# Cross-attention loop reordered: f32 scores in 32x64 tiles, row-tiled transposes, four column tiles for the values

## The edit

Keys and queries are kept as plain f32 instead of two fp32r parts. The scores are one f32 product per group of two heads, with 32 rows of contraction and 64 output rows (8 products per batch instead of 12). Probabilities are transposed in two row halves of 64 (16 transposes per batch instead of 8). The values get a 17th column of ones, so that the sum of the probabilities comes out of the product, and attend takes four column tiles of 32 (32 f32 products of 17 columns instead of 16 of 32). ScalarE no longer sums, VectorE no longer forms the low part of keys or queries, GpSimd masks the queries in one instruction. The rounds are reordered and probs and pT have two buffers.

```diff
-                act.activation(qT[0][:, :, g * GW:(g + 1) * GW], ps[:, 4:6, :], ACT.Copy, scale=float(XD) ** -0.5).then_inc(q_copied, 1)
+                act.activation(qT[:, :, g * GW:(g + 1) * GW], ps[:, 4:6, :], ACT.Copy, scale=float(XD) ** -0.5).then_inc(q_copied, 1)
...
-                dve.wait_ge(q_copied, g + 1)
-                cols = slice(g * GW, (g + 1) * GW)
-                nc.vector.scalar_tensor_tensor(out=qT[1][:, :, cols], in0=ps[:, 4:6, :], scalar=float(XD) ** -0.5,
-                                               in1=f32(qT[0][:, :, cols]), op0=ALU.mult, op1=ALU.subtract).then_inc(q_split, 1)
...
-            def mask_queries(n, u):
-                for dst, src in ((qh, qT[0]), (ql, qT[1])):
-                    for c in range(DC):
-                        last = nc.gpsimd.tensor_tensor(dst[:, u, c], f32(src[:, c, bass.ds(n * NQ, NQ)]).unsqueeze(1).broadcast_to([P, HH, NQ]),
-                                                       mask[:, :, :], ALU.mult)
+            def mask_queries(n, u, reused):
+                if reused:
+                    pool.wait_ge(s_mm, (n - 1) * RB)
+                heads = mask[:, :, :].unsqueeze(1).broadcast_to([P, DC, HH, NQ])
+                nc.gpsimd.tensor_tensor(q[:, u], qT[:, :, bass.ds(n * NQ, NQ)].unsqueeze(2).broadcast_to([P, DC, HH, NQ]),
+                                        heads, ALU.mult).then_inc(q_masked, 1)
...
-                    act.activation(kh[:, u, c, :], ps[:, 4 + c, 0:KP], ACT.Identity, bias=bk[:, c:c + 1]).then_inc(k_hi, 1)
+            def keys_out(n, u, c):
+                act.wait_ge(k_mm, n * DC + c + 1)
+                act.activation(k[:, u, c, :], ps[:, 4 + c, 0:NK], ACT.Identity, bias=bk[:, c:c + 1]).then_inc(k_ready, 1)
...
-                    act.activation(probs[:, r, 0:NK], ps[:, r, 0:NK], ACT.Exp, bias=nmax[:, u, r:r + 1],
-                                   accum_out=rsum[:, u, r:r + 1]).then_inc(exp_done, 1)
+                    act.activation(probs[:, u, r, 0:NK], ps[:, r, 0:NK], ACT.Exp, bias=nmax[:, u, r:r + 1]).then_inc(exp_done, 1)
...
-                    for m, (i, j) in enumerate(THREE):
-                        for half in range(2):
-                            heads = slice(half * ROWS, (half + 1) * ROWS)
-                            last = nc.tensor.matmul(ps[:, 2 * c + half, 0:KP], q2[i][heads, u, c].rearrange("p h n -> p (h n)"),
-                                                    k2[j][heads, u, c, :], start=m == 0, stop=m == 2)
+                    pe.wait_ge(k_ready, n * DC + c + 1)
+                    if reused:
+                        pe.wait_ge(exp_done, (n - 1) * RB + 2 * c + 2)
+                    for g in range(4):
+                        dims, rows = slice(g * NQ, (g + 1) * NQ), slice(g % 2 * ROWS, g % 2 * ROWS + ROWS)
+                        last = nc.tensor.matmul(ps[rows, 2 * c + g // 2, 0:NK], q[dims, u, c].rearrange("p h n -> p (h n)"),
+                                                k[dims, u, c, :], start=True, stop=True)
...
-                    for r in range(RB):
-                        last = nc.tensor.transpose(ps[:, 4 + kb, r * P:(r + 1) * P], probs[:, r, kb * P:(kb + 1) * P], ident[:, :])
+                    for r in range(RB):
                         for half in range(2):
+                            rows, cols = slice(half * ROWS, (half + 1) * ROWS), (kb * RB + r) * ROWS
+                            last = nc.tensor.transpose(ps[:, 4 + half, cols:cols + ROWS], probs[rows, u, r, kb * P:(kb + 1) * P], ident[rows, rows])
...
-                        for pair in range(2):
-                            rows = slice(pair * ROWS, (pair + 1) * ROWS)
-                            last = nc.tensor.matmul(ps[rows, 7, r * PW:(r + 1) * PW], pT[:, kb, r * P + pair * ROWS:r * P + (pair + 1) * ROWS],
-                                                    v[:, u, kb, r * RW + pair * PW:r * RW + (pair + 1) * PW], start=kb == 0, stop=kb == 1)
+                        for h in range(4):
+                            rows, cols = slice(h * NQ, (h + 1) * NQ), (kb * RB + r) * ROWS + h % 2 * NQ
+                            last = nc.tensor.matmul(ps[rows, 7, r * VW:(r + 1) * VW], pT[:, u, h // 2, cols:cols + NQ],
+                                                    v[:, slot, kb, r * 4 + h, :], start=kb == 0, stop=kb == 1)
...
             def one(it, b, more, before):
                 n, u = it * BT + b, b % 2
                 if more >= 2:
-                    keys(n + 2, u, True)
+                    scores(n + 2, u, True)
+                if more >= 1:
+                    turn_probs(n + 1, 1 - u, more >= 2, False, True)
...
-                attend(n, u)
-                if more >= 2:
-
-                    pe.wait_ge(v_ready, n + 2)
-                    values(n + 2, u)
-                if more >= 1:
-                    turn_probs(n + 1, more >= 2)
-                if more >= 2:
-                    scores(n + 2, u)
+                attend(n, u, b)
+                if more >= 3:
+                    keys(n + 3, 1 - u, True, True)
+                    values(n + 3, 1 - u, True)
```

More of the change, by code:

```diff
@@ L101, in program @@
             with ExitStack() as cross:
-                qT = [cross.enter_context(nc.sbuf_tensor(f"qT_{x}", [P, DC, T], F32R)) for x in ("hi", "lo")]
+                qT = cross.enter_context(nc.sbuf_tensor("qT", [P, DC, T], F32))
                 first = CrossFirst(nc, t, cross)
@@ L173, in __init__ @@
         self.mask8 = sb("mask8", [P, 8, NQ])
-        self.mask = sb("mask", [P, 4, NQ])
+        self.mask4 = sb("mask4", [P, 4, NQ])
+        self.mask = sb("mask", [P, 2, NQ])
         self.ones = sb("ones_cross", [P, 1])
@@ L289, in phase_queries @@
         ints_ready, ints_turned, ints_copied = sem("ints_ready"), sem("ints_turned"), sem("ints_copied")
-        q_mm, q_ready, q_turned, q_copied, q_split = (sem(n) for n in (
-            "q_mm", "q_ready", "q_turned", "q_copied", "q_split"))
+        q_mm, q_ready, q_turned, q_copied = (sem(n) for n in ("q_mm", "q_ready", "q_turned", "q_copied"))
         vlast_mm, vlast_ready, vlast_stored = sem("vlast_mm"), sem("vlast_ready"), sem("vlast_stored")
@@ L498, in phase_cross @@
 def phase_cross(nc, t, X, wpT_h, wpT_l, mv, ps, qT, ident, vlast_dram, first):
-    HH = XH // 4
+    HH = 2
     ROWS = P // 2
-    PW = RW // 2
+    VW = XD + 1
     ctx = ExitStack()
@@ L515, in phase_cross @@
         cl = sb("cl", [P, 2, DC, KP], F32R)
[L516 to L522, removed]
+        k = sb("k", [P, 2, DC, NK])
+        q = sb("q_masked", [P, 2, DC, HH, NQ])
+        v = sb("v", [P, BT, 2, XH, VW])
+        vl = sb("vl", [P, BT, RB, VW])
+        last_part = sb("last_part", [P, 2, RB, VW])
         otile = sb("otile", [P, D])
@@ L548, in phase_cross @@
         CREDIT = 2
-        AHEAD = 3
+        AHEAD = 4
+        PADS = 4
         def rounds(eng, one):
@@ L564, in last_values @@
             def last_values(batch, b):
-                for pair in range(2):
-                    rows = vlast_dram[batch].rearrange("a (r s d) -> (a r) s d", r=RB, s=2)[:, pair, :].partition_broadcast(ROWS)
-                    sp.dma_start(vl[pair * ROWS:(pair + 1) * ROWS, b], rows).then_inc(vl_loaded[b], 16)
+                for h in range(4):
+                    rows = vlast_dram[batch].rearrange("a (r s d) -> (a r) s d", r=RB, s=4)[:, h, :].partition_broadcast(NQ)
+                    sp.dma_start(vl[h * NQ:(h + 1) * NQ, b, :, 0:XD], rows).then_inc(vl_loaded[b], 16)
             for b in range(BT):
@@ L618, in one @@
                 if more >= 1:
[L619 to L623, removed]
+                    last_key(n + 1, 1 - u, (b + 1) % BT, it + (b + 1) // BT + 1)
+                if more >= 3:
+                    mask_queries(n + 3, 1 - u, True)
+                if more >= 4:
+                    context_lo(n + 4, u, b)
+            for n in range(3):
+                context_lo(n, n % 2, n)
+                mask_queries(n, n % 2, n >= 2)
             pool.wait_ge(first.b_loaded, 48)
[L625 to L628, removed]
+            pool.wait_ge(pad_ready, PADS)
+            last_key(0, 0, 0, 1)
+            context_lo(3, 1, 3)
             rounds(pool, one)
@@ L633, in _, with context_hi, exps, probs_out @@
             act.wait_ge(first.b_loaded, 48)
-            def context_hi(n, slot, loads):
+            def context_hi(n, u, slot, loads, reused):
                 act.wait_ge(ctx_loaded[slot], loads * 16)
[L637 to L641, removed]
-                    act.activation(kh[:, u, c, :], ps[:, 4 + c, 0:KP], ACT.Identity, bias=bk[:, c:c + 1]).then_inc(k_hi, 1)
-            def exps(n, u, half):
+                if reused:
+                    act.wait_ge(v_mm, n - 1)
+                act.activation(ch[:, u, :, 0:NK], craw[:, slot], ACT.Copy).then_inc(ctx_hi, 1)
+            def keys_out(n, u, c):
+                act.wait_ge(k_mm, n * DC + c + 1)
```

(165 more changed lines are left out.)

41 lines of the change are left out of this document (19 added, 22 removed).

## What the kernel has to compute

```python
def _L0_xattn_ref(x, cond, wq, bq, wkv, bkv, wp, bp):   # x (64, 32, 256), cond (64, 257, 256)
    q = _qdq(x) @ _qdq(wq).T + bq
    kv = cond @ wkv.T + bkv
    k, v = jnp.split(kv, 2, axis=-1)
    # q, k, v reshaped to 16 heads of 16
    attn = jax.nn.softmax(jnp.einsum('bnhd,bmhd->bhnm', q, k) / np.sqrt(16), axis=-1)
    o = jnp.einsum('bhnm,bmhd->bnhd', attn, v).reshape(B, N, C)
    return _qdq(o) @ _qdq(wp).T + bp
```

## Where the time went without the edit

| | before |
|---|---|
| time, median of 3 | 1199.62 us (1198.42 to 1200.17) |
| profiled execution: time, span | 1198.54 us, 1196.8 us |
| busy: PE, PEld, DVE, ACT, POOL | 88%, 74%, 61%, 42%, 40% |
| granted TensorE clock, mean | 0.929 |
| probs (exp) L647, ACT | 256 of 483 ns |
| scores L849, PE | 3 x 256 of 279 to 332 ns |
| probability transposes L860, PE | 512 of 276 ns |
| attend L884, PE | 2048 of 225 ns |

### Its profile

How to read it: one execution, slowest core, us unless ns; L and a number is a source line. 1 busy time by engine, 2 the same in 40 slices (tenths; PEclk the granted TensorE clock), 3 DMA queues, 4 the chain that set the end, 5 groups by cost and what they waited for, 6 DMA issues and landing times. The chain is left out here.

```text
span 1196.8 us, 26898 instructions
## 1 busy us (share of the span) xinstructions
PE 1054.1 (88%) x9028; PEld 886.1 (74%) x9028; DVE 735.2 (61%) x2057; ACT 504.2 (42%) x1289; POOL 475.8 (40%) x640
## 2 busy tenths in 40 slices
PE   2369999999999999589999999976679999999980
PEld 2359999999998999468888888866666666666650
DVE  7957878888888888645455554556853333333326
ACT  1345665665665666333333332322104444444430
POOL 4535555555555554142001010000026666676630
PEclk9789999999999999689999999995559999999995
DMA  7112221222221221200000000009613333333328
GB/s 222 52 32 47 54 55 45 54 55 52 48 54 49 50 55 25 66 19 1 1 2 1 1 0 1 1 1 381 261 37 98 99 101 101 100 100 100 102 62 348
DMA packets 78832, 87.74 MB, mean 73 GB/s; under 512 B 42544, under 2 KB 68592, under 8 KB 78128
## 3 DMA queue, kind: packets, MB, share of 16 engines
q1 hardware_dynamic: 68816, 59.83, 16.1%
q0 software_dynamic: 9120, 26.47, 7.5%
q10 hardware_dynamic: 832, 0.59, 0.3%
HBM read 69.89 MB, written 16.97 MB: 73 GB/s over the span
## 5 line engine op out<-in xcount | busy, mean ns | idle before, releaser
L1745 PE MATMUL ps<-wgu,xT_e 128*128 x380 | 160.3, 545 | 0.3 <-issue 0.3
L647 ACT ACTIVATE probs<-ps,nmax 128x257 f32<-128x257 f32 x256 | 120.1, 483 | 64.6 <-DVE nmax L707 64.6
L1706 DVE COPY aT<-ps 128x256 f32<-128x256 f32 x95 | 40.3, 424 | 163.5 <-PE ps L1754 163.5
L1647 POOL DMA_INDIRECT xg<-token_rows,from_row x95 | 92.2, 971 | 107.1 <-issue 82.7
L590 POOL TENSOR_TENSOR cl<-craw,ch 128x514 fp32r<-128x514 f32 x64 | 76.4, 1193 | 134.3 <-ACT ch L637 134.3
L1652 POOL DMA_INDIRECT pair_rows<-y,to_row x95 | 93.7, 986 | 60.5 <-ACT y L1680 58.4
L1745 PEld LDWEIGHTS ps<-wgu,xT_e 128*128 128x128 f32 x380 | 72.8, 192 | 41.2 <-issue 36.5
L1763 PE MATMUL ps<-wd,aT 128*128 x380 | 97.9, 381 | 0.4 <-ACT y L1680 0.4
L697 DVE SCALAR_TENSOR_TENSOR kl<-ps,bk,kh 128x258 fp32r<-128x258 f32 x128 | 56.4, 482 | 58.2 <-ACT kh L642 58.2
L707 DVE TENSOR_REDUCE nmax<-ps 128x2 f32<-128x514 f32 x128 | 83.3, 674 | 0.2 <-PE ps L849 0.2
L831 PE MATMUL ps<-ch,wkv_h 128*128 128x258 f32 x256 | 77.5, 303 | 5.4 <-POOL cl L590 5.3
(11 more groups left out here) (269 smaller groups left out, 2914.8 us busy)
## 6 DMA issues: line engine op xcount, KB each, us to landing
craw<-in_ctxT SPq DMA_DIRECT2D x64, 257.0 KB, 2.8
wgu<-in_eGU SPq DMA_DIRECT2D x4, 2560.0 KB, 16.7
wgu<-pair_rows SPq DMA_DIRECT2D x4, 2048.0 KB, 15.1
wd<-in_eWd SPq DMA_DIRECT2D x1, 6144.0 KB, 34.1
vl<-vlast_scratch SPq DMA_DIRECT2D x128, 32.0 KB, 2.6
sraw<-in_sWqkv SPq DMA_DIRECT2D x4, 768.0 KB, 6.6
resid<-in_x SPq DMA_DIRECT2D x4, 512.0 KB, 9.7
self_wraw<-in_sWo SPq DMA_DIRECT2D x2, 1024.0 KB, 8.8
```

The source lines that it names most:

```text
L647: act.activation(probs[:, r, 0:NK], ps[:, r, 0:NK], ACT.Exp, bias=nmax[:, u, r:r + 1], accum_out=rsum[:, u, r:r + 1]).then_inc(exp_done, 1)
L1647: nc.gpsimd.indirect_dma_start(out=xg[b][:, :], out_offset=None, in_=rows, in_offset=bass.IndirectOffsetOnAxis(ap=from_row[:, i:i + 1], ax ...
L1745: last = nc.tensor.matmul(ps[:, i % 2, 0:2 * UW], xT[:, i % NW, c * P:(c + 1) * P], wgu[:, bass.ds(at + c * 2 * CW, 2 * UW)], start=c == 0 ...
```

## On the chip

New time over old: 0.9727, so faster.

| | before | after |
|---|---|---|
| time, median | 1199.76 us (1198.42 to 1200.17) | 1166.14 us (1164.22 to 1170.55) |
| ratio, 95% interval | | 0.9727 [0.9695, 0.9759] |
| span of the profiled execution | 1196.8 us | 1162.7 us |
| granted TensorE clock, mean | 0.929 | 0.926 |

The change makes the kernel 2.7% faster, where 1233 us was predicted.

What follows compares the result with a forecast made beforehand. TensorE was taken to bound the cross loop: scores +0.15, transposes -0.2 and attend +0.65 gave +0.6 us per batch, +38 us over 64, less about 3 us elsewhere, so 1233 us, range 1185 to 1262.

Steps and rivals of the forecast that it cites:

- the 3 us that the prediction took off: Query phase and look-ahead: four fewer low-part instructions on VectorE and perhaps fewer small waits, about -3 us.
- TensorE alone bounds the loop: Cross loop: TensorE busy 179.5 of 180 us, so work taken from VectorE, ScalarE and GpSimd ends nothing.
- The step that failed: attend: Attend in the cross loop: doubling to 64 instructions takes 1.7 to 2.1 us, +0.65 to +1.05 per batch, likeliest +0.65.
- floor per instruction: Attend: 33 ns per instruction, shared with 128-column tiles, looked like a minimum; 27 to 33 ns assumed.
- the other case: Attend paced by columns in the array: stays near 1.0 us, transposes 0.6 us, kernel about 1180 us; faster given 0.2.
- Scores: Scores in the cross loop: 16 instructions of 257 columns take about 1.1 us against 0.92, +0.15 us per batch.
- Transposes: Probabilities in the cross loop: 16 half-high transposes take 0.6 to 0.95 us against 0.97 for 8, -0.2 us per batch.
- I expect no new wait: Reordered rounds: each exp and copy comes more than a projection's time before its use, so no wait is added.

## Afterwards

### Why the prediction was wrong

The main cause of the measured 33.6 us: TensorE sets the pace of the cross loop, and two narrower tilings made its stream of instructions shorter. Attend, the product of the probabilities with the values, went from two column tiles of 64 to four of 32, and the transposes of the probabilities from full height to two row halves. With both put back and everything else of the change kept, the kernel took 1194.03 us, ratio to the kernel before 0.9984 [0.9966, 1.0003], against 0.9727 for the change. About 30 of the 33.6 us lie in the loop; the 4.5 us ahead of the first attend (it starts at 84.5 instead of 89.0 us) are no more than kernels with the same code ahead of the loop differ by (83.5 to 89.3 us), so the 3 us that the prediction took off for that part are neither shown nor refuted.

**That TensorE alone bounds the loop was right for the kernel before.** It was busy 179.5 of 180 us at full granted clock. With the two tilings put back, VectorE had 224 instead of 261 us of work in 320, TensorE's round was about as long as before (6.31 against 6.37 us), and the time was the same within 0.3%. After the change it is no longer TensorE alone (see the wait below).

**The step that failed: attend.** The prediction took 33 ns per instruction of attend as a floor per instruction (27 ns at the least), since a product of the self-attention with quite another shape passed at 34 ns, and concluded that 64 instructions instead of 32 take at least 0.65 us more. There is no such floor: 64 instructions in four column tiles of 32 pass at 8.8 ns each, 0.74 us against 1.06 us before. With the tiles made 64 wide again the pace was 29 ns, and it stayed 29 ns when, in these two tiles, the moving columns were halved from 34 to 17. So in attend neither the number of instructions nor the moving columns set the time, but the stationary tiles: how wide they are and how many stand side by side, which no run took apart.

The term was +0.65 us per batch and measured -0.32: 0.97 us x 64 = 62 us, which is about the whole distance from 1233 to 1166. That it fits so well is partly luck. The wait below, which was put at nothing, cost 0.36 us per batch, 23 us; transposes, scores and the projections of keys and values together came out 0.37 us per batch, 24 us, shorter than in the sum, and the two cancel.

The shared pace could have been seen through. The product of the self-attention had stationary tiles twice as wide (128 columns against 64) and twice as many of them (four against two). Counted in one tile, its instructions came every 4 x 34 = 136 ns and those of attend every 2 x 33 = 66 ns: half the width, half the time. The prediction did name the other case, that columns in the array and not instructions set the pace, at 1180 us; but it gave faster only 0.2, and its range began above that, at 1185.

The Trainium skill, in "TensorEngine Tiling (Array Packing)", section "Instruction Overhead", gives each matmul about 60 cycles of overhead. By that page, with 2.4 GHz at the full granted clock, an estimate for 64 instructions is 1.6 us; the trace has 0.74 us, so in this case the rule does not hold for instructions that go to four column tiles in turn. Its section "Key Properties" says that different tiles can load weights and multiply in parallel. The trace agrees as far as it goes: 64 loads, of 110 ns each by the profile, and their 64 products, of 186 ns each, pass together within the 0.74 us.

**Scores and transposes were about right.** Scores were put at +0.15 us and measured +0.11 (1.03 against 0.92 us). Transposes were put at -0.2 us and measured -0.33 (0.64 against 0.97 us). With full transposes alone put back the kernel took 1172.89 us, ratio 0.9811 [0.9789, 0.9833].

**"I expect no new wait" was wrong.** The reordered rounds put the projection of the next keys directly behind attend, into the PSUM banks that VectorE and ScalarE copy the transposed probabilities from. VectorE's copy starts only once the transposes end, and then takes 0.69 us itself, as long as attend now does (first row below); and once in each tile it also waits its turn behind other work. The timeline of VectorE after the change, in an ordinary round and in one that also adds the projected tile:

```profile
304.73 0.69 DVE L713 COPY pT<-ps 128x512 f32<-128x512 f32 x1 [0.33 <-PE ps L868]
...
309.28 0.48 DVE L739 SCALAR_TENSOR_TENSOR xsum<-ps,scale_o,resid 128x256 f32<-128x256 f32 x1 [1.94 <-PE ps L881]
309.68 0.68 DVE L700 TENSOR_TENSOR v<-ps,bv_bc 128x512 f32<-128x512 f32 x1
...
310.28 0.42 DVE L745 BATCH_NORM_STATS2 stats_o<-xsum 128x6 f32<-128x256 f32 x1
310.61 0.68 DVE L706 TENSOR_REDUCE nmax<-ps 128x2 f32<-128x514 f32 x1
...
311.20 0.28 DVE L749 TENSOR_SCALAR resid<-xsum 128x256 f32 x1
...
311.40 0.18 DVE L750 BATCH_NORM_AGGREGATE mv_one<-stats_o 128x2 f32<-128x6 f32 x1
311.49 0.66 DVE L713 COPY pT<-ps 128x512 f32<-128x512 f32 x1
```

In that second round the transposes ended at about 310.8 us, the copy (L713) began at 311.49, and the keys at 312.30 after 0.83 us of idle TensorE. In the other three rounds of a tile the wait was 0.20 to 0.21 us; the mean is 0.36 us per round. TensorE idled 19.2 of 320 us. With half of the values' projection issued ahead of the keys the idle time fell to 4.2 us and the kernel took 1150.88 us, ratio 0.9616 [0.9586, 0.9646]: 13 us less by the ratios. In the middle of the loop a round became 0.37 us shorter, the whole of the wait.

So in the changed kernel the wait took back what the shorter attend gave (-0.32 and +0.36 us). The four tiles of attend still count, since the wait swallows a longer attend only in part: with attend alone put back into two tiles the kernel took 1176.92 us, ratio 0.9834 [0.9801, 0.9868], 1.1% more than the change.

**Not in the sum:** keys and values back to back took 2.93 us against about 3.1 us before, when each stood behind a product of another tiling. The rows show where: the first product behind another tiling passes in 0.20 to 0.22 us (305.56 to 305.76 us after the change, 306.44 to 306.66 before), each later one in 0.12. These roughly 0.2 us per round more than pay for the longer scores; no run changed them alone.

### What to carry to other kernels

A shared pace of two unlike shapes is no proof of a floor: count first how often an instruction starts in one tile of each, and see whether that goes with the columns of the tile (here 66 ns for 64 stationary columns, 136 ns for 128). It is a question to ask and no rule: the half-high transposes, with 128 stationary columns in two row tiles, came every 40 ns, 80 ns in one tile. When an engine that bounds a loop gets a shorter stream, ask which buffer it now reaches before it is free; two savings that each open the same wait are worth less one by one (1.1% and 0.8%) than together (2.6%), and a stretch of independent work moved in front of the wait is nearly free (here it brought 13 us).

### What was not expected of the hardware

Matmul instructions in four column tiles of 32, 17 columns each, start every 8.8 ns at full granted clock, each with its own weight load. In two column tiles of 64 they start every 29 ns, whether they move 17, 32 or 34 columns. f32 scores in tiles of 32 rows by 64 columns, 16 instructions of 257 columns, take 1.03 us, hardly more than the 12 fp32r products in row tiles of 64 that they replace (0.92 us). Transposes of half the height, 16 in two row tiles, take 0.64 us where 8 full ones take 0.97 us.
